# Moving the turns, the ext copies, the ctx products and half of the z copies in a two-layer CIN kernel

**Profile.** One profiled execution on the slowest core, in us unless ns is written; L12 is line 12 of the kernel. 1 busy time (PEld: TensorE's weight loads), 2 busy tenths in 40 slices (PEclk: granted clock), 3 DMA queues, 4 the chain that ended last, 5 costly groups with the idle time before them and its releaser, 6 DMA issues.

```text
span 263.4 us, 5023 instructions
## 1 busy us (share of the span) xinstructions
PE 237.9 (90%) x2071; PEld 216.2 (82%) x2071; DVE 121.7 (46%) x234; ACT 97.9 (37%) x167; POOL 130.5 (50%) x140
## 2 busy tenths in 40 slices
PE   3809877999997699999999999999999999999796
PEld 3709765668987699999899899998989999998795
DVE  6989563366743266460246562605365542311000
ACT  2561152124374432413825443155535231324303
POOL 6788777777777777777777777710000000000000
PEclk9965979599999899999999999999999999999799
DMA  6488002777721677760037767300577740000000
GB/s 178 109 302 325 9 5 65 220 236 234 210 63 22 187 213 219 229 197 8 9 93 224 232 208 220 87 5 0 186 225 229 232 155 0 0 2 0 2 0 0
DMA packets 22958, 33.87 MB, mean 129 GB/s; under 512 B 5123, under 2 KB 9238, under 8 KB 22809
## 3 DMA queue, kind: packets, MB, share of 16 engines
q1 hardware_dynamic: 18712, 32.48, 38.1%
q0 software_dynamic: 4224, 1.09, 3.6%
HBM read 6.95 MB, written 0.00 MB: 26 GB/s over the span
## 4 chain that ended last, share of the span: by engine, by line
PE 86%; ACT 5%; DVE 3%; DMA 2%; issue 2%; SPq 1%; DVEq 0%
PE bank L754 39%; PE bank L787 15%; PE bank L776 9%; PE bank L739 3%; PE bank L848 3%; PE bank L818 3%; PE bank L828 2%; PE bank L804 2%; PE bank L762 2%; ACT ext L391 2%; DMA right<-turned 1%; PE bank L796 1%; PE bank L901 1%; PE bank L797 1%; PE bank L879 1%
## 5 line engine op out<-in xcount | busy, mean ns | idle before, releaser
L375 POOL DMA_INDIRECT emb<-in_tbl,ids x132 | 129.3, 980 | 41.2 <-issue 39.9
L754 PE MATMUL bank<-wr,right 117*128 117x128 f32 x768 | 98.8, 283 | 0.3 <-DVE right L554 0.3
L754 PEld LDWEIGHTS bank<-wr,right 117*128 117x128 f32 x768 | 92.6, 197 | 6.1 <-issue 3.8
L554 DVE TENSOR_TENSOR right<-right,bank 117x1024 f32<-117x1024 f32 x48 | 58.1, 1216 | 21.6 <-DMA right<-turned 21.6
L430 ACT COPY z_sb<-bank 128x320 f32<-128x320 f32 x64 | 40.6, 736 | 63.6 <-PE bank L776 63.3
L787 PE MATMUL bank<-z_sb,w 128*128 128x128 f32 x312 | 42.0, 289 | 0.9 <-ACT z_sb L430 0.9
L564 DVE TENSOR_TENSOR diag<-bank,own 128x156 f32<-128x156 f32 x64 | 16.0, 312 | 57.1 <-PE bank L762 57.1
L787 PEld LDWEIGHTS bank<-z_sb,w 128*128 128x128 f32 x312 | 38.1, 199 | 3.4 <-issue 2.1
L776 PE MATMUL bank<-diag,x_sb 64*128 64x160 f32 x256 | 26.1, 322 | 2.8 <-issue 2.8
L776 PEld LDWEIGHTS bank<-diag,x_sb 64*128 64x128 f32 x256 | 18.4, 186 | 6.9 <-issue 3.4
L754 PE MATMUL bank<-wr,prod 78*128 78x128 f32 x128 | 18.0, 285 | 1.3 <-DVE prod L549 0.9
(11 more groups left out here) (106 smaller groups left out, 163.0 us busy)
## 6 DMA issues: line engine op xcount, KB each, us to landing
right<-turned SPq DMA_DIRECT2D x96, 234.0 KB
left<-turned SPq DMA_DIRECT2D x45, 78.0 KB
w<-in_w SPq DMA_DIRECT2D x1, 2496.0 KB
emb<-in_tbl,ids POOLq DMA_INDIRECT x132, 2.3
wt<-in_wt SPq DMA_DIRECT2D x2, 512.0 KB
z_sb<-in_tbl SPq DMA_DIRECT2D x9, 62.5 KB
right<-in_tbl SPq DMA_DIRECT2D x6, 78.1 KB
right<-in_w SPq DMA_DIRECT2D x1, 448.0 KB, 3.3
```

What stands on the lines that cost most here:

```text
L375: nc.gpsimd.indirect_dma_start(out=emb[:, t % NE, f * D:(f + 1) * D], out_offset=None, in_=A[f"tbl_{f}"], in_offset=bass.IndirectOffsetOnA ...
L554: nc.vector.tensor_tensor(right[rc % NR][0:R], right[rc % NR][0:R], ps_left[q % 2][0:R, :].unsqueeze(1).to_broadcast([R, 2, COLS]), ALU.mu ...
L754: last = nc.tensor.matmul(x[:, j * O:(j + 1) * O], prod[:, j * P:(j + 1) * P], wr[0:r, k, :], start=(k == 0 and j == 0), stop=(k == KT - 1 ...
```

**Old kernel.**

| | us |
|---|---|
| time, median of 3 | 266.41 (266.07 to 268.24) |
| the profiled execution's own time | 265.19 |
| its span | 263.4 |
| PE busy | 237.9 (90%) |
| VectorE busy | 121.7 (46%) |
| ACT busy | 97.9 (37%) |
| GpSimd busy | 130.5 (50%) |
| chain that ended last | PE 86%, ACT 5%, VectorE 3%, DMA 2% |

**Task.**

```python
e = jnp.stack([tbl_0[ids[:, 0]], ..., tbl_38[ids[:, 38]]], axis=1)     # 512 x 39 x 16
Xi = e
for W in (W0, W1):                                # W0: 39*39 x 128, W1: 39*128 x 128
    z = jnp.einsum('bmd,bnd->bdmn', e, Xi)
    Xi = jnp.einsum('bdp,po->bod', z.reshape(B, D, -1), W)
    res.append(Xi)
z = jnp.sum(jnp.concatenate(res, axis=1), axis=-1)                     # 512 x 256
h = jnp.concatenate([z, dense_ctx], axis=1)
h = jnp.maximum(h @ W_top1 + b_top1, 0.0)
h = jnp.maximum(h @ W_top2 + b_top2, 0.0)
y = h @ W_top3
```

**Change tried.**

- Tile ext: the copy of the first 33 fields is three instructions that are put at different chunks of the group ahead of the turn; the other fields come in two copies, the last field by itself, each written to all four places. `extend_early` for tiles 2 and 3 stands in chunks 1 and 2 of the group ahead of the turn, before that chunk's z copy.
- Turns: in groups 7 and 11 the turn stands behind chunk 1 rather than chunk 0; the left copy of these groups and of group 3 stands behind a z copy.
- z copies: VectorE takes every odd one, ACT every even one, in all groups. The last z of the last group has a bank of its own.
- ctx products: ahead of the loop, around `look_up(1)`, in four banks, rather than behind the chunks of group 0. Half of the comparisons for tile 1 come ahead of the weight sums.
- The first right block is made by TensorE from `turned` and an identity, rather than by DMA; VectorE multiplies it out of PSUM by a copy of `left` in SBUF.
- `UNREAD`, matmuls whose result is not read, is 5 rather than 8.

```diff
-EARLY = 32
+EARLY = NF - BACK
+EXT = 5
...
-UNREAD = 8
+UNREAD = 5
...
+def turn_chunk(q):
+    return 0 if q < GROUPS else 1
...
-        ps_ctx = bank[1]
+        ps_ctx = [bank[7], bank[6], bank[1], bank[7]]
+        ps_unread = bank[0]
+        ps_right_first = [bank[4], bank[3]]
...
+        def z_bank(q, j):
+            return ps_mlp if (q, j) == (GS - 1, SUB - 1) else turn_bank("z", q, j)
...
                 for i in range(1, CHUNKS):
-                    load_right(q * CHUNKS + i)
+                    if (q, i) != (0, 1):
+                        load_right(q * CHUNKS + i)
...
+            def extend_early(t, i):
+                if i == 0:
+                    if t:
+                        act.wait_ge(s_turn, 4 * t)
+                    if t < LOOK_T:
+                        act.wait_ge(s_look_emb, sum(len(looked[u]) for u in range(t + 1)))
+                    act.wait_ge(s_gather_early[t], 16 * gathered(t, 0, EARLY))
                 fields = emb[:, t % NE, :].rearrange("p (f d) -> p d f", d=D)
+                nc.scalar.copy(ext[:, :, BACK + i * NF:BACK + i * NF + EARLY], fields[:, :, 0:EARLY]).then_inc(s_ext, 1)
+
+            def extend_late(t, f0, f1):
+                fields = emb[:, t % NE, :].rearrange("p (f d) -> p d f", d=D)
+                nc.scalar.copy(windows(ext[:, :, :], f0 - EARLY, (NF, 4), (TURNED, D), (1, f1 - f0)),
+                               fields[:, :, f0:f1].unsqueeze(1).to_broadcast([P, 4, D, f1 - f0])).then_inc(s_ext, 1)
+
+            def extend_rest(t):
+                act.wait_ge(s_gather[t], 16 * gathered(t, EARLY, NF - 1))
+                extend_late(t, EARLY, NF - 1)
+                act.wait_ge(s_gather_last[t], 16)
+                extend_late(t, NF - 1, NF)
...
-            extend_early(0)
-            extend_late(0)
+            take_ctx(0)
+            take_ctx(1)
+            for i in range(3):
+                extend_early(0, i)
+            extend_rest(0)
             take_turned_a(0)
+            act.wait_ge(s_left_first, 1)
+            nc.scalar.copy(left[0][0:R, :], ps_left[0][0:R, :]).then_inc(s_left_first_sb, 1)
+            take_ctx(2)
+            take_ctx(3)
...
-                    if i == 0 and turns_first(q):
-                        extend_late(q // GROUPS + 1)
                     if q > 0 and i == 0:
                         take_x1(q - 1)
-                    if i == 0 and turns_first(q):
+                    if turns_first(q) and i == turn_chunk(q):
                         take_turned_a(q // GROUPS + 1)
...
-                    if i == 1 and q < GS - 1:
+                    if i == 1 and q < GS - 1 and not turns_first(q):
                         take_left(q + 1)
+                    if turns_first(q + 1) and q >= GROUPS and 1 <= i < 3:
+                        extend_early((q + 1) // GROUPS + 1, i - 1)
                     if q > 0 and 1 <= i < 3:
                         take_z(q - 1, 2 * i - 2)
-                        take_z(q - 1, 2 * i - 1)
+                    if turns_first(q + 1) and q < GROUPS and i == 2:
+                        extend_early(1, 0)
+                        extend_early(1, 1)
+                    if i == turn_chunk(q) + 1 and turns_first(q):
+                        take_left(q + 1)
...
                     if i == CHUNKS - 1 and turns_first(q + 1):
-                        extend_early((q + 1) // GROUPS + 1)
+                        extend_early((q + 1) // GROUPS + 1, 2)
+                        extend_rest((q + 1) // GROUPS + 1)
...
-            for j in range(SUB):
+            for j in (0, 2):
                 take_z(GS - 1, j)
...
+                if rc == 0:
+                    for n in range(2):
+                        dve.wait_ge(s_right_first, n + 1)
+                        last = nc.vector.tensor_tensor(right[0][0:R, n, :], ps_right_first[n][0:R, :], left[0][0:R, :],
+                                                       ALU.mult)
+                    last.then_inc(s_prod, 1)
+                    return
...
-                    multiply(c + 3)
+                    if turns_first(q) and turn_chunk(q) == 1 and i in (1, 2):
+                        if i == 2:
+                            multiply(c + 2)
+                            multiply(c + 3)
+                    else:
+                        multiply(c + 3)
+                    if q > 0 and 1 <= i < 3:
+                        take_z_d(q - 1, 2 * i - 1)
...
-            look_up(1)
+            pe.wait_ge(s_ctx_in, 16 * 3)
+            part_of_ctx(0)
+            pe.wait_ge(s_look_emb, len(looked[0]))
+            part_of_ctx(1)
             pe.wait_ge(s_wr_a, len(ps_place))
             pe.wait_ge(s_wr_d, len(ps_place))
+            part_of_ctx(2)
+            look_up(1)
+            pe.wait_ge(s_from_ctx, 2)
+            part_of_ctx(3)
...
+            for n, k in enumerate(tiles_of(1)):
+                nc.tensor.matmul(ps_right_first[n][0:R, :], ident[0:TURNED, k:k + R], turned[0][0:TURNED, 0, :],
+                                 start=True, stop=True).then_inc(s_right_first, 1)
...
-                    if i == 0 and turns_first(q):
+                    if turns_first(q) and i == turn_chunk(q):
                         turn_tile(q // GROUPS + 1)
-                    if q == 0:
-                        if i:
-                            pe.wait_ge(s_from_ctx, i)
-                        nc.tensor.matmul(ps_ctx[:, :], wt1_ctx[:, i * P:(i + 1) * P], ctx_t[:, :],
-                                         start=True, stop=True).then_inc(s_ctx, 1)
```

More of the change, by code:

```diff
@@ L239, in turn_bank, with z_copy @@
             return ps_turn[turn_order.index(entry) % 3]
+        def z_bank(q, j):
+            return ps_mlp if (q, j) == (GS - 1, SUB - 1) else turn_bank("z", q, j)
+        def z_copy(copy, q, j):
+            t, g = divmod(q, GROUPS)
+            n, h = divmod(j, HALVES)
+            b0 = g * GB + n * 2 * BB
+            return copy(z_sb[t % 2][:, :, b0:b0 + 2 * BB].rearrange("n m (i h b) -> n h i b m", i=2, h=HALVES)[:, h],
+                        z_bank(q, j)[:, 0:BB * MX].rearrange("n (i b m) -> n i b m", i=2, m=MX))
         def x_bank(q):
@@ L280, in cin_tower @@
         s_gather = [sem(f"s_gather{t}") for t in range(TILES)]
+        s_gather_last = [sem(f"s_gather_last{t}") for t in range(TILES)]
         s_ext = sem("s_ext")
@@ L289, in cin_tower @@
         s_left_first = sem("s_left_first")
+        s_right_first = sem("s_right_first")
+        s_left_first_sb = sem("s_left_first_sb")
         s_prod = sem("s_prod")
@@ L296, in cin_tower @@
         s_z_sb = sem("s_z_sb")
+        s_z_sb_d = sem("s_z_sb_d")
         s_r2 = sem("s_r2")
@@ L333, in load_left @@
                 t, g = divmod(q, GROUPS)
+                if q == NL:
+                    sp.wait_ge(s_prod, 2)
                 if q > NL:
@@ L370, in _ @@
                 if t >= NE:
-                    pool.wait_ge(s_ext, 3 * (t - NE + 1))
+                    pool.wait_ge(s_ext, EXT * (t - NE + 1))
                 for f in range(NF):
@@ L377, in _ @@
                         in_offset=bass.IndirectOffsetOnAxis(ap=ids[:, t, f:f + 1], axis=0),
-                    ).then_inc(s_gather_early[t] if f < EARLY else s_gather[t], 16)
+                    ).then_inc(s_gather_early[t] if f < EARLY else s_gather[t] if f < NF - 1 else s_gather_last[t], 16)
         def take_turned(copy, t, b):
@@ L386, in _ @@
         def _(act):
-            def extend(t, f0, f1):
-                fields = emb[:, t % NE, :].rearrange("p (f d) -> p d f", d=D)
[L390 to L407, removed]
+            def extend_early(t, i):
[5 more added lines that the diff above has]
+                    act.wait_ge(s_gather_early[t], 16 * gathered(t, 0, EARLY))
+                fields = emb[:, t % NE, :].rearrange("p (f d) -> p d f", d=D)
+                nc.scalar.copy(ext[:, :, BACK + i * NF:BACK + i * NF + EARLY], fields[:, :, 0:EARLY]).then_inc(s_ext, 1)
[8 more added lines that the diff above has]
+                extend_late(t, NF - 1, NF)
             def take_turned_a(t):
@@ L415, in take_left @@
                 act.wait_ge(s_left_in[q % NL], 48 * ((q + 1) // NL))
+                if q == 1:
+                    act.wait_ge(s_from_ctx, M1)
                 if q >= 2:
@@ L426, in take_z, with take_ctx @@
                 act.wait_ge(s_z, q * SUB + j + 1)
[L427 to L431, removed]
+                z_copy(nc.scalar.copy, q, j).then_inc(s_z_sb, 1)
+            def take_ctx(m):
+                act.wait_ge(s_ctx, m + 1)
+                nc.scalar.activation(from_ctx[:, m, :], ps_ctx[m][:, :], ACT.Identity,
+                                     bias=b1[:, m:m + 1]).then_inc(s_from_ctx, 1)
             def take_r2(t):
@@ L478, in _ @@
                 nc.scalar.copy(wr[:, k0:k1, :], ps[:, 0:k1 - k0, 0, :]).then_inc(s_wr_a, 1)
-            extend_early(0)
-            extend_late(0)
+            act.wait_ge(s_ctx_in, 16 * 3)
+            take_ctx(0)
[3 more added lines that the diff above has]
```

(68 more changed lines are left out.)

**Estimate beforehand.** The prediction took TensorE to bound the main loop. Its terms, -6.5 + 2.3 - 0.9 - 1.4, summed to -6.5 us, giving 259.9 us, range 257.2 to 262.8.

**After the run.** The edit saved 2.6% of the run time.

The changed kernel takes 259.68 us (259.12 to 260.13, 4 runs) against 266.5 us (266.07 to 268.24): the ratio is 0.9735, 95% interval 0.9692 to 0.9777. The forecast was 259.9 us.

The account below looks back on a forecast made before the run.

Parts of the forecast that it names:

- TensorE is the bound in the main loop: Main loop: the chain of waits is almost all PE, so gains come only where PE stands or runs at half clock.
- 5 to 6 us less at the start: Start: first right block by two PE products, ctx in gaps ahead of the loop; 5 to 6 us less by group 1.
- The turn of tile 1 can start near 76.7, 3.8 us sooner: Turn of tile 1: last gather issued at 74.03, then landing and a short copy; start near 76.7 instead of 80.46.
- a short copy: Ahead of the turn of tile 1: with a short copy, the turn can start near 76.7.
- TensorE standing about 3 us ahead of it: Ahead of the turn of tile 1: PE stands about 3 us.
- Group 4 begins 6.5 to 7 us earlier: Group 4, begun at 93.81 before, begins 6.5 to 7 us earlier.
- The removed wait takes with it what chunk 3 lost to the clock: Behind the turn: the 2.02 us wait goes, and most of chunk 3's loss (3.67 us against 2.0).
- In group 6 the ext piece makes TensorE wait 2.3 us: Group 6: ACT awaits 33 gathers of tile 2, z copy ends near 119.2; PE, due at 117.0, waits about 2.3 us.
- The tail returns 0.8 and 0.6 us: End: last z copies split between ACT and VectorE return 0.8 us at the interact and 0.6 of the 1.22.
- a loop forecast at -5.1 us (-6.5 + 2.3 - 0.9): Loop: -6.5 us at group 4, 2.3 given back in group 6, 0.9 returned by shorter waits at the later turns.
- a tail forecast at -1.4: End: splitting the last z copies between ACT and VectorE, -1.4 us in the sum.

**Why the total was right and the steps to it were not.**

The main cause of the gain is two waits of TensorE that are gone, one in group 3 and one at the end. With the whole rebuilt start put back, the rest of the change still shortened the span by 4.2 of the 5.4 us (259.2 against 263.4).

The first wait is in group 3. There ACT copied `left`, which it had to await from DMA, ahead of the z copies that TensorE's second interact needed; the interact stood 2.02 us, and the next chunk took 3.67 us at reduced clock. With the left copy put behind the z copies, and nothing else changed, the kernel before took 0.9923 (0.9858 to 0.9988) of its time. The stretch from group 3 to the first interact of group 4 shrank by 2.8 us, of which 0.9 us was lost again before group 6.

The other is the tail: with the last four z copies shared by ACT and VectorE, and a bank of its own for the last, the 4.26 us from `output` to the last layer 2 became 2.75. With them put back the changed kernel took 262.46 us instead of 259.68; 1.5 us of that is the tail by its rows, and the rest arose ahead of it, in code that was the same. Alone in the kernel before, the tail gave 0.9954 (0.9899 to 1.001).

The start comes third: with it put back the kernel took 261.24 us, 1.6 more, which is not clear of noise. The parts of the loop don't add up, either. In the changed kernel the stretch from group 3 to the first interact of group 4 takes 19.53 us, against 18.84 before: the wait for `left` is gone, and the wait ahead of the turn, with the clock behind it, costs more than that one did. The 2.1 us by which group 4's interact comes sooner are what this leaves of a start that was 2.8 us ahead at group 3. With the old start and all the rest of the change that stretch took 16.42 us. So most of what the new start gains is lost again where it meets the gathers.

Step by step, in the order of the prediction:

- "TensorE is the bound in the main loop": held. The loop's rows behind group 4 keep the lead they have there: 2.1 us at group 4's first interact, 2.2 us at the end of the loop.
- "5 to 6 us less at the start": between the two profiles it was 3.7 us at group 1 (60.39 to 56.71) and 2.8 us at group 3. Over four profiles with the old start and four with the new one, group 1 began 5.0 us sooner in the mean, so the size was near. It was also foreseen that most of it doesn't reach the end, because the turn of tile 1 meets its gathers: with the start put back the span was 1.2 us longer.
- "The turn of tile 1 can start near 76.7, 3.8 us sooner": this failed, and it is the step that went wrong. It began at 79.08, 1.4 us sooner. Two terms were too small and one was missing. The last gather was taken as issued at 74.03 and was issued at 74.87, mainly because one gather of the set-up was stretched by 1.6 us; 0.8 us of that was left at this gather. Its landing, taken as 2.35 us behind the issue, took 2.8 us, 0.4 us more. And "a short copy" was said to stand behind it, where three long pieces of ext and the short ones stood in a row, 3.9 us, behind the 33rd field, which landed only at 74.93; a short copy behind the last gather (near 77.6) would have let the turn begin about 1.0 us sooner, by my estimate from these rows.
- "TensorE standing about 3 us ahead of it": 2.93 us, but by luck, as both TensorE and the last copy came 2.4 us later than forecast. What the sum did not hold is the clock: it fell to half, 3.75 us for the turn and 2.99 us for the next chunk, 2.7 us more than at full speed.
- "Group 4 begins 6.5 to 7 us earlier": 2.4 us. Even with the turn's gathers made earlier the rest is not to be had: with six of tile 1's fields loaded plainly, the turn began at 77.29 and group 4 at 88.47, but a right block came late from DMA, the clock fell again, and the kernel took 258.96 us, 0.7 less.
- "The removed wait takes with it what chunk 3 lost to the clock": held. It was 3.67 us and is 2.05 us.
- "In group 6 the ext piece makes TensorE wait 2.3 us": the chain was right, the size not. ACT stood 6.30 us for the gathers until 119.90, and its z copy ended at 121.6, later than the 119.2 forecast; but TensorE came there 4.6 us later than forecast, at 121.61 rather than 117.0, so it waited only 0.10 us.
- "The tail returns 0.8 and 0.6 us": 1.5 us measured. The last layer 2 also took 8.95 us in place of 10.60. That was not foreseen, and its cause stays open: in two kernels that had the old waits of the tail, it took 8.98 and 8.97 us as well. So these waits alone don't bring it about. The 10.60 us stand in one profile only; its mean granted clock, 0.948, is also that of 10 of 18 further runs of the kernel before, so a slow last layer 2 may be usual there, which no rows show.

So a loop forecast at -5.1 us (-6.5 + 2.3 - 0.9) gave -2.2, and a tail forecast at -1.4 gave -3.1. The medians differ by 1.4 us more than the spans (6.8 against 5.4), since the profiled run of before was below its median and that of after above. The total of 259.9 against 259.68 us is a sum of errors that cancel.

What the title names last, VectorE taking every second z copy in all groups, is worth nothing that shows: with ACT taking all of them but in the last group the kernel took 259.61 us, though ACT was busy 16 us longer. Moving the turns of tiles 2 and 3 behind chunk 1 was not tried alone. The waits for ext ahead of them (two, 0.9 us together) are gone, and two waits for the copies of the turned tile (0.8 us together) have come, so little is gained there. By the ratios the left copy is worth 0.8 per cent, the tail 0.5 (alone) to 1.0 (put back), the start 0.3: 1.5 to 2.0 per cent against 2.65 of the whole. Each has an interval of 0.6 to 0.9 per cent each way, and the parts lean on each other, so whether anything is left over, and for what, stays open.

The clock is read from rows. The granted clock of the stretch from 80 to 83 us was 0.50, the lower level, 1.2 GHz, behind the 2.93 us wait; at 89 to 95 us, where it had been 0.66 and 0.77 before, it was 1.00. The Trainium skill's page "TensorE: Matmul & The Clock Gate", section "HAM oscillation — how this bites in real kernels", describes bursts of matmuls that wait for DMA in between and start again at half rate. The trace agrees in kind, with 3.75 us for a turn that takes 2.05. The length of the wait alone does not tell when: the turn took 3.65 us behind a wait of 1.21 us in the kernel with six fields loaded plainly, and 2.04 us behind one of 1.19 us in that with the old start.

**What to carry to other kernels.**

Where one engine both awaits a DMA for later work and drains PSUM for the engine that bounds the kernel, put the draining first; moving that one copy was worth about 2 us here (0.3 to 3.8 by its interval), where putting back the whole rebuilt start cost 1.6, not clear of noise. Before counting what an earlier start gives, look for the next fixed arrival (here a gather train, 1.25 us each), take its landing time from a stretch where the other queues are as busy as they will be, and look whether the new start itself delays it. A piece of work split up to be done early is early only if each piece waits for its own inputs.

**What the runs showed of the hardware.**

A gather lands later when the right blocks are moving. The 33rd field of tile 1 landed 5.06 us behind its issue in the changed kernel, while DMA moved 217 GB/s; 5.05 us at 231 GB/s in that with the tail put back; 3.9 us at 219 GB/s with the old start; 3.3 us at 121 GB/s with ACT taking the z copies. The last gather of the tile, with DMA at 10 and 7 GB/s in the first and the last of these, took 2.8 and 2.3 us. The Trainium skill's page "DMA: Bandwidth & Descriptors", section "Queues, rings and completion order", says that each DMA engine takes packets from its busy queues in turn. That would fit; no run here shows whether it is the cause.

One gather's instruction took 2.52 us, where 0.95 is usual, while VectorE ran comparisons that the change had moved there, and every later gather came later for it. Timeline of the changed kernel:

```profile
30.49 2.52 POOL L400 DMA_INDIRECT emb<-in_tbl,ids  x1 [0.30 <-issue]
31.10 1.79 DVE L665 TENSOR_SCALAR z_sb<-turned,look_first_f 125x1152 bf16<-125x1152 f16 x4
```

The Trainium skill's page "SBUF — State Buffer", section "Who interferes with whom", says that a tensor_scalar of VectorE can take the port pair that it shares with GpSimd, and that the other then blocks fully. The trace agrees for this gather, 2.52 against 0.95 us, and the three other profiles with the new start have one like it (2.49, 2.52 and 2.63 us). With the old start, where VectorE ran the eight comparisons in a row, the gathers beside them took 1.41 us at most, so not every gather beside them is held for long. The last gather of tile 1 was issued at 73.07 to 74.04 in the four kernels with the old start, and at 74.87 to 75.91 in the three with the new one that make all gathers.

The set-up ahead of the loop differs from run to run in the same code: the last 35 matmuls that place the weights began at 28.54 us in the changed kernel's profile and at 27.06 us in that of the kernel with ACT taking the z copies, whose code is the same up to there. Group 3 began 2.4 us apart, and the spans differ by 0.6 us.
